# Graph attention over a dense adjacency matrix: where the first tile's attention and the last loop step's work stand, and the place of the last tile's shared gather

## The edit

Three things are moved; the computation is the same.

1. Step 4 attends tile 0 "late": VectorE does its first half behind the search of tile 2 and its second half behind the conversion of chunk 3; TensorE returns the child logits and sends the shares at the end of its step. Steps 5, 6 and 7 then attend tiles 1, 2 and 3 in the ordinary way, and no step attends two.
2. In step 63, VectorE begins with the search of tile 61; the operations of tile 59's attention stand between those of the search. Its two multiplications move into the code behind the loop, behind the conversion of tile 63's last chunk. TensorE sends tile 59's shares last in this step; ScalarE copies the search's begin number ahead of the exponential.
3. GpSimd issues three own gathers of tile 63, then the shared one, then the other two. VectorE adds tile 63's own logits behind the returned ones.

```diff
-    FIRST_STEP = 5
-    DOUBLE_STEPS = (6,)
-    AT_STEP = {5: 0, 6: 2, 7: 3}
+    KEPT = 5
...
+        def is_late(t):
+            return isinstance(t, int) and t == 0
...
 # GpSimd
-            def fetch(t, k):
-                for s in range(OWN):
+            def fetch(k, slots):
+                for s in slots:
...
-                fetch(t, k)
+                early = OWN - 2 if is_last(t) else OWN
+                fetch(k, range(early))
                 fetch_edge(t, k)
+                fetch(k, range(early, OWN))
...
 # ScalarE, step
-                attended, ak, _ = attends(i, r)
+                attended, ak, _ = at(i, r, ATTENDED)
                 listed, fk, _ = at(i, r, LISTED)
-                kept, sk, _ = follows(i, r)
-                if catches_up(i, r):
-                    exponentials(attended - 1, 1 - ak % 2)
-                    keep_out(kept - 1, 1 - sk % 2)
+                kept, sk, _ = at(i, r, KEPT)
...
-                    if q == SCALAR_CHUNKS[0] and is_tile(attended):
+                    if q == SCALAR_CHUNKS[0] and is_last(now):
+                        keep_begin(listed, fk % 2)
+                    if q == SCALAR_CHUNKS[0] and is_tile(attended) and not is_late(attended):
                         exponentials(attended, ak % 2)
-                    if q == SCALAR_CHUNKS[0] and is_tile(listed):
+                    if q == SCALAR_CHUNKS[0] and is_tile(listed) and not is_last(now):
                         keep_begin(listed, fk % 2)
                 if is_tile(listed):
                     keep_record(listed, fk)
                     keep_ends(listed, fk % 2)
+                if is_late(attended):
+                    exponentials(attended, ak % 2)
...
 # VectorE: attend_alone is cut in two behind shift_logits: attend_begin, attend_end
                 if taking:
                     take_surplus(taken_of, tk)
-                    if catches_up(i, r):
-                        make_edge_index(taken_of, tk)
-                        attend_alone(attended - 1, (ak - 1) % LISTS)
...
                 if attending:
                     sum_edge_share(attended, ak % 2)
-                if converting and not is_last(t):
+                if is_late(attended):
+                    attend_begin(attended, ak)
+                if converting:
                     convert(t, b, 2 * n + k // 2, VECTOR_CHUNKS[1:])
+                if is_late(attended):
+                    attend_end(attended, ak)
...
+            def last_step():
+
+                s, u, v, y, z = range(TILES - 5, TILES)
+                landed = 2 * (z // LISTS) + 1
+                find_words(v, 1)
+                take_surplus(u, slots(u))
+                find_codes(v, 1)
+                make_edge_index(u, slots(u))
+                find_first8(v, 1)
+                spread_child_out(s, slots(s), s // LISTS)
+                remove_first8(v, 1)
+                make_to_row(s, slots(s))
+                find_next8(v, 1)
+                add_logits(s, slots(s), s // LISTS)
+                count_surplus(v, 1)
+                mark_lone(v, 1)
+                add_more_logits(s, 1)
+                place_lone(v, 1)
+                split_codes(v, 1, slots(v))
+                join_codes(v)
+                leak_logits(s, 1)
+                make_index(v, slots(v))
+                mask_logits(s, slots(s))
+                convert(z, 1, landed, VECTOR_CHUNKS[0:1])
+                find_max(s, 1)
+                carry_more(v, 1, slots(v))
+                shift_logits(s, 1)
+                compare_ends(v, 1)
+                make_to_edge(v, 1, slots(v))
+                sum_exps(s, 1)
+                invert_sums(s, 1)
+                make_shares(s, 1)
+                pick_shares(s, slots(s))
+                sum_edge_share(s, 1)
...
             convert(z, 1, 2 * (z // LISTS) + 1, VECTOR_CHUNKS[1:])
+            multiply_own(s, slots(s))
+            multiply_edge(s, slots(s))
             carry_more(y, 0, slots(y))
...
-            add_logits(z, slots(z), z // LISTS)
             spread_out(z)
             add_more_logits(z, 1)
+            add_logits(z, slots(z), z // LISTS)
             leak_logits(z, 1)
...
 # TensorE, step
-                if catches_up(i, r):
-                    return_child(attended - 1, (ak - 1) % LISTS)
-                    add_up(added - 1, (dk - 1) % LISTS)
-                    send_shares(attended - 1, (ak - 1) % LISTS)
-                if is_tile(attended):
+                if is_tile(attended) and not is_late(attended):
                     return_child(attended, ak)
                 if is_tile(added):
                     add_up(added, dk)
...
-                if is_tile(attended):
+                if is_tile(attended) and not is_late(attended) and not last:
                     send_shares(attended, ak)
                 if is_tile(packed):
                     pack(packed, nk % 2, (2, 3))
                 if is_tile(listed):
                     record_edges(listed, fk)
+                if is_late(attended):
+                    return_child(attended, ak)
+                if is_late(attended) or last:
+                    send_shares(attended, ak)
```

More of the change, by code:

```diff
@@ L554, in gather @@
                 wait_apart(pool, product_made, t - LISTS + 1)
-                fetch(t, k)
+                early = OWN - 2 if is_last(t) else OWN
+                fetch(k, range(early))
                 fetch_edge(t, k)
+                fetch(k, range(early, OWN))
             for r in range(LISTS):
                 gather(0, r)
-            with pool.Fori(1, TILES // LISTS) as i:
+            with pool.Fori(1, TILES // LISTS - 1) as i:
                 for r in range(LISTS):
                     gather(i, r)
+            for r in range(LISTS):
+                gather(TILES // LISTS - 1, r)
         @block.scalar
@@ L1003, in multiply_edge, with attend_begin @@
                     .then_inc(product_made, 1)
-            def attend_alone(t, k):
+            def attend_begin(t, k):
                 b = k % 2
@@ L1014, in attend_alone, with attend_end @@
                 shift_logits(t, b)
+            def attend_end(t, k):
+                b = k % 2
                 sum_exps(t, b)
@@ L1028, in step @@
                 taken_of, tk, _ = at(i, r, TAKING)
-                attended, ak, before = attends(i, r)
+                attended, ak, before = at(i, r, ATTENDED)
                 b, fb = k % 2, fk % 2
                 converting = is_tile(t) and not (isinstance(t, int) and t < 2)
-                finding, taking, attending = is_tile(listed), is_tile(taken_of), is_tile(attended)
+                finding, taking = is_tile(listed), is_tile(taken_of)
+                attending = is_tile(attended) and not is_late(attended)
                 if taking:
                     take_surplus(taken_of, tk)
-                    if catches_up(i, r):
-                        make_edge_index(taken_of, tk)
-                        attend_alone(attended - 1, (ak - 1) % LISTS)
                 if attending:
                     spread_child_out(attended, ak, before)
-                if taking and not catches_up(i, r):
+                if taking:
                     make_edge_index(taken_of, tk)
@@ L1098, in step, with step_or_last @@
                     multiply_edge(attended, ak)
-            every_step(dve, step)
-            u, v, y, z = range(TILES - 4, TILES)
             def slots(t):
                 return t % LISTS
+            def last_step():
[31 more added lines that the diff above has]
+                sum_edge_share(s, 1)
+            def step_or_last(i, r):
+                if is_last(at(i, r)[0]):
+                    last_step()
+                else:
+                    step(i, r)
+            every_step(dve, step_or_last)
+            s, u, v, y, z = range(TILES - 5, TILES)
             def spread_out(t):
@@ L1449, in step @@
             def step(i, r):
+                last = is_last(at(i, r)[0])
                 packed, nk, _ = at(i, r, PACKED)
                 listed, fk, _ = at(i, r, LISTED)
-                attended, ak, _ = attends(i, r)
-                added, dk, _ = follows(i, r)
-                if catches_up(i, r):
-                    return_child(attended - 1, (ak - 1) % LISTS)
-                    add_up(added - 1, (dk - 1) % LISTS)
-                    send_shares(attended - 1, (ak - 1) % LISTS)
-                if is_tile(attended):
+                attended, ak, _ = at(i, r, ATTENDED)
+                added, dk, _ = at(i, r, SUMMED)
+                if is_tile(attended) and not is_late(attended):
                     return_child(attended, ak)
```

## The program it belongs to

```python
# x: 8192 x 128 f32; adj: 8192 x 8192 of 0.0 and 1.0, density 0.000488281 (about 4 ones in a row)
h  = jnp.maximum(_layernorm(x, axis=-1), 0.0)
wh = jnp.matmul(h, weight).reshape(n, H, OUT_PER_HEAD)          # H = 4, OUT_PER_HEAD = 32
logit_parent = jnp.einsum('nhf,hf->nh', wh, a_src)
logit_child  = jnp.einsum('nhf,hf->nh', wh, a_dst)
e   = jax.nn.leaky_relu(logit_parent[:, None, :] + logit_child[None, :, :], 0.2)
att = jnp.where(adj[..., None] > 0, e, NEG_BIG)
att = jax.nn.softmax(att, axis=1)
return x + jnp.einsum('njh,jhf->nhf', att, wh).reshape(n, -1)
```

## Baseline

| what | value |
|---|---|
| time, median of 3 runs (lowest to highest) | 758.12 us (757.09 to 759.02) |
| the profiled execution's own time | 758.95 us |
| its span in the profile | 757.1 us |
| mean granted clock of TensorE | 0.832 of full speed |
| DVE, PE, ACT, POOL busy | 90%, 74%, 72%, 62% |
| HBM traffic | 406 GB/s over the span; 299.12 MB moved |
| share of "DMA adj_ring<-in_adj_dram" in the chain that ended last | 49% |
| own gathers (L540, POOL) | 320, mean 1241 ns of one |
| shared gathers (L547, POOL) | 64, mean 1054 ns of one |

### One profiled run, no edit

How to read it: one execution, slowest core, us unless ns; L and a number is a source line. 1 busy time by engine, 2 the same in 40 slices (tenths; PEclk the granted TensorE clock), 3 DMA queues, 4 the chain that set the end, 5 groups by cost and what they waited for, 6 DMA issues and landing times.

```text
span 757.1 us, 12731 instructions
## 1 busy us (share of the span) xinstructions
PE 557.3 (74%) x2722; PEld 367.7 (49%) x2757; DVE 679.1 (90%) x2804; ACT 546.7 (72%) x663; POOL 471.3 (62%) x397
## 2 busy tenths in 40 slices
PE   2886668777787777787787778777877677678766
PEld 1752246544455455454454444554454444345445
DVE  8957789989999999899889889999999989998995
ACT  2857857777777787778777777777768777776720
POOL 3003767776777787657666666666656765765573
PEclk9996788878888888878878888878879989987887
DMA  8999999999999999999999999999999999999931
GB/s 325 427 424 424 413 381 411 411 412 414 415 414 416 413 415 413 413 415 415 416 415 415 416 414 415 414 416 417 414 413 419 412 415 414 416 415 414 412 118 30
DMA packets 53318, 299.12 MB, mean 395 GB/s; under 512 B 11072, under 2 KB 12736, under 8 KB 20531
## 3 DMA queue, kind: packets, MB, share of 16 engines
q1 hardware_dynamic: 41010, 281.36, 90.5%
q0 software_dynamic: 12288, 17.55, 6.6%
HBM read 298.78 MB, written 8.52 MB: 406 GB/s over the span
## 4 chain that ended last, share of the span: by engine, by line
DMA 55%; DVE 15%; PE 9%; issue 7%; POOL 7%; ACT 6%; POOLq 1%; SPq 0%; ACTq 0%; DVEq 0%
DMA adj_ring<-in_adj_dram 49%; POOL near_all L540 6%; DMA near_all<-table,edge_index 6%; ACT edge L586 5%; PE words L1401 4%; DVE found L835 2%; DVE edge L793 2%; DVE stats L751 2%; PE summed L1443 1%; DVE work L782 1%; DVE codes_left L850 1%; PE words L1363 1%; DVE found L854 1%; DVE codes L840 1%; ACT edge L592 1%
## 5 line engine op out<-in xcount | busy, mean ns | idle before, releaser
L540 POOL DMA_INDIRECT near_all<-table,index x320 | 397.1, 1241 | 253.7 <-issue 226.1
L1401 PE MATMUL words<-edge,eye_bits 128*128 128x512 bf16 x990 | 269.5, 411 | 7.3 <-issue 4.6
L586 ACT ACTIVATE edge<-adj_ring 128x2048 bf16<-128x2048 f32 x124 | 236.3, 1906 | 32.1 <-DMA adj_ring<-in_adj_dram 27.2
L592 ACT ACTIVATE edge<-edge 128x2048 bf16<-128x2048 bf16 x124 | 236.8, 1910 | 3.9
L793 DVE TENSOR_SCALAR edge<-adj_ring 128x2048 bf16<-128x2048 f32 x132 | 164.1, 1245 | 25.0 <-DMA adj_ring<-in_adj_dram 23.6
L1401 PEld LDWEIGHTS words<-edge,eye_bits 128*128 128x128 bf16 x1024 | 102.6, 114 | 139.4 <-issue 50.2
L1424 PE MATMUL small<-child_more,work 128*128 128x44 f32 x128 | 29.4, 322 | 149.5 <-DVE work L926 149.5
L1443 PE MATMUL summed<-work,eye 128*128 128x128 f32 x640 | 123.5, 364 | 1.0 <-DVE work L1000 1.0
L1443 PEld LDWEIGHTS summed<-work,eye 128*128 128x128 f32 x640 | 114.5, 271 | 1.2 <-DVE work L1000 1.2
L1424 PEld LDWEIGHTS small<-child_more,work 128*128 128x128 f32 x128 | 22.9, 225 | 154.3 <-DVE child_more L920 154.1
L835 DVE MAX8 found<-words 128x8 int32<-128x256 f32 x256 | 91.0, 418 | 6.1 <-PE words L1401 4.7
(11 more groups left out here) (104 smaller groups left out, 772.7 us busy)
## 6 DMA issues: line engine op xcount, KB each, us to landing
adj_ring<-in_adj_dram SPq DMA_DIRECT2D x256, 1024.0 KB, 17.6
near_all<-table,index POOLq DMA_INDIRECT x320
table<-near_all SPq DMA_DIRECT2D x4, 1056.0 KB, 11.6
x_all<-in_x_dram SPq DMA_DIRECT2D x4, 1024.0 KB, 10.2
out_dram<-x_all SPq DMA_DIRECT2D x3, 1024.0 KB, 17.1
near_all<-table,edge_index POOLq DMA_INDIRECT x64, 5.5
out_dram<-x_all SPq DMA_DIRECT2D x1, 512.0 KB, 23.8
out_dram<-x_all SPq DMA_DIRECT2D x1, 256.0 KB, 2.1
```

Source lines behind the costliest of these rows:

```text
L540: pool.indirect_dma_start(near[k][:, s, :], None, table, bass.IndirectOffsetOnAxis(ap=index[k][:, s:s + 1].bitcast(U32), axis=0), bounds_c ...
L586: nc.scalar.activation(edge[b][:, q * CHUNK:(q + 1) * CHUNK], adj_ring[:, b * CHUNKS + q, :], ACT.Sign) \
L592: nc.scalar.activation(edge[b][:, q * CHUNK:(q + 1) * CHUNK], edge[b][:, q * CHUNK:(q + 1) * CHUNK], ACT.Relu).then_inc(edges_by_scalar, 1)
L1401: done = nc.tensor.matmul(words[b][:, h * BANK:(h + 1) * BANK], eye_bits[:, c, :], edge[b][:, at:at + BANK], start=False, stop=(c == BITS ...
```

## Forecast, written ahead of the run

Between the ends the adjacency stream was taken to bound the kernel; 758.1 us plus 0.6 at the start and 1.4 at the end gave 760.1, stated as 760.0 us, range 757.4 to 762.2 us.

## Measured

Run time went up by 0.77%.

| | before | after |
|---|---|---|
| time, median (lowest to highest) | 758.03 us (757.09 to 759.02), 4 runs | 764.02 us (762.63 to 765.56), 4 runs |
| ratio of the times | | 1.0077, 95% interval 1.0062 to 1.0092 |
| the profiled execution's own time, its span | 758.95, 757.1 us | 762.63, 760.8 us |
| mean granted clock of TensorE | 0.832 | 0.867 |

The change costs 6.0 us. The profiled execution after is the fastest of its four and the one before is at the slow end of its own, so the two traces show 3.7 us of the loss.

What follows compares the result with a forecast made beforehand.

Steps and rivals of the forecast that it cites:

- +0.6 us at the start: Around step 4's late attention of tile 0: the stream's pause is moved, not removed, and slightly longer, costing +0.6 us.
- +1.4 us at the end: From step 63 on: net cost of the later child return and shares, after the gain from the shared gather moved forward.
- the pause of the stream: Around the double step near the start, DMA share 0.94 from 110 to 120 us: about 1.3 us lost, all there to win.
- The late attention: Tile 0 attended late in step 4: serial, so that step grows by some 5 us and ring slots are released later.
- its strongest rival: Late attention fits the ring's slack, the 1.3 us pause goes, the tail keeps only earlier gathers: 755.3 us; faster 0.12.
- Tile 62's search: Behind step 63's packing: starts about 3.2 us later than 722.12 us, with the shares sent last.
- TensorE's late start: Step 63: tile 59's child return starts about 2.4 us later than 714.00 us, with all packing of tile 62 behind it.
- sending the shares last: In step 63, tile 59's shares: the other 0.8 us of the 3.2 us delay at tile 62's search.
- From tile 62's search to tile 63's gathers: Behind step 63: of the 3.2 us delay, some 2.5 us reach tile 63's gathers.
- The moved multiplications: Two multiplications of tile 59 moved behind the loop: they fill a wait of 1.2 us and cost nothing.
- The shared gather ahead of the last two own ones: Tile 63's gathers at the end: takes the 1.0 us from 746.80 to 747.84 off the chain.

## Review

### Why the prediction was wrong

The prediction was 760.0 us, in a range of 757.4 to 762.2 us, as the sum of +0.6 us at the start and +1.4 us at the end; measured were 764.02 us against 758.03 us. The direction of the sum and the mechanism at the end were right, the end's size was not: TensorE's work behind its late start was priced at a clock that it did not keep, and part of the delay was taken to vanish ahead of tile 63's gathers, where all of it arrived. The term for the start was wrong too.

**The main cause.** In the last loop step VectorE makes the spread child logits and the row matrix of tile 59 between the operations of tile 61's search instead of ahead of it. TensorE's program has the child return of tile 59 first and the packing of tile 62 behind it. It starts 5.66 us behind tile 62's last conversion instead of 3.03 us, and everything that hangs on tiles 62 and 63 follows; VectorE has nothing that fills the time and waits 2.80 and 1.39 us in this step. With the new last step alone the kernel took 763.75 us against 758.47 us; with the whole change, but those two small operations put ahead of the search, 759.48 us. With only the reading of tile 61's words moved ahead of them in the old kernel, half the delay, it took 760.14 us against 758.19 us.

**The start: taken as +0.6 us, measured as nothing.** The prediction held that the pause of the stream would be moved with tile 0's late attention and grow. It went: the DMA share from 110 to 120 us is 1.00 instead of 0.94, and no pause stands elsewhere in its place (411 GB/s from 80 to 90 us, 408 from 90 to 100). With the new start alone the kernel took 758.34 us against 758.47 us. The late attention was priced about right, at 5 us: from tile 2's search to tile 3's it is 15.17 us after the change and 10.44 us before (13.83 us with the new start alone), and from there to the next search 11.53 instead of 15.70 us. The step that failed is that this delay would hold up the stream. VectorE's conversions came 1.2, 2.1 and 3.5 us later (85.44, 95.48 and 98.89 instead of 84.21, 93.37 and 95.38 us), and the stream kept its pace: the ring had the slack that the prediction named only as its strongest rival. The 1.3 to 1.5 us that the stream gained between 80 and 130 us did not show at the end, and the runs don't tell where they went.

**Tile 62's search: predicted 3.2 us later, measured 4.0.** TensorE's late start was foreseen at 2.4 us and measured as 2.6, and sending the shares last had the other 0.8 us and takes 0.7. The remaining 0.7 us had no term: TensorE's work was priced at the pace of the trace before, and from the child return to the matmul behind packing that records tile 61's edges it took 8.48 instead of 7.81 us. The granted clock from 717 to 720 us was 0.82 before and 0.50 after, from 720 to 722 us 1.00 and 0.58, which are mostly the level of 2.4 GHz before and mostly that of 1.2 GHz after. Before, TensorE had idled 2.74 us and ran at 0.50 only from 715 to 718 us, while it summed tile 58; after, it had idled 4.66 us and ran at 0.50 until 721 us, through that sum and into the packing. The Trainium skill, in "TensorE: Matmul & The Clock Gate", Part 1, says that "the default state is throttled, and activity releases the throttle". The traces here agree: the 0.50 follows TensorE's idling in both, and the clock is 1.00 from 722 to 725 us after sustained packing. In the old kernel with only the words read first, 1.30 us of delay ahead of TensorE became 2.57 us at the search of tile 62.

**Sending the shares last** costs 0.7 us in the trace after: tile 62's search starts 1.02 us behind the start of the record of tile 61's edges instead of 0.31 us, since VectorE waits for the shares. With the shares back in the middle of packing the kernel took 762.32 us against 758.19 us, 4.1 us more instead of 6.0. The trace of that kernel doesn't show this gain: TensorE waits 0.92 us for the shares in the middle of packing, and tile 62's search starts 0.4 us later than in the trace after. What this part is worth in the whole change stays open, between 0.7 us by the trace and about 2 us by the medians. With the child return first and the shares still last, 1.0 us was left in all.

**From tile 62's search to tile 63's gathers: predicted to shrink from 3.2 to 2.5 us, measured to grow from 4.0 to 4.7.** The prediction let 0.7 us vanish on the way without giving a reason; GpSimd's queue, in which the gathers stand back to back in the old trace, would be one. At tile 62 the queue does swallow 0.6 us: its index is made 4.6 us later and its first gather starts 4.0 us later. But tile 63's gathers hang on tile 63's own index, and there the queue had nothing to swallow: the first gather starts 1.36 us behind the start of the operation that makes the index before the change (736.48, 735.12 us) and 1.48 us after it (741.02, 739.54 us). So the index's delay of 4.5 us arrives whole, GpSimd idles 0.84 us ahead of the gather, and this one starts 30.16 us behind tile 62's last conversion instead of 25.51 us. Gathers that stand back to back in the old trace don't show that the queue is a buffer. The 0.6 us on top of the 4.0 come in between the two searches, 0.45 of them a gap ahead of one MAX8 that is in every trace with the new last step and whose cause the runs don't show.

**The moved multiplications cost nothing**, as predicted: from the conversion of tile 63's last chunk to the search of tile 63 it is 3.31 us after the change, with the two multiplications inside, and 3.30 us before.

**The shared gather ahead of the last two own ones: predicted 1.0 us, not shown.** In the trace with this part alone the child return did leave the chain, but the last own gather landed 4.55 us behind its start, where the last shared one had taken 2.80 us. In the full change the child return stayed in the chain: TensorE was still summing tile 62, VectorE waited 2.00 us for the returned logits (751.75 us), and the own rows had landed by the next operation (751.88 us). Alone it gave 757.69 us against 758.47 us, ratio 0.9992 with an interval from 0.9974 to 1.0011, which holds both 1 us and nothing. Set against the trace with the new last step alone, the trace of the full change has the logits 0.9 us sooner, but the medians show nothing (764.02 us against 763.75 us).

Summed from the trace after, behind tile 62's last conversion and against the prediction's terms: +4.0 us instead of +3.2 at tile 62's search, +4.7 instead of +2.5 at tile 63's gathers, +3.6 us instead of +1.4 at the last copy of the result (45.88 against 42.28 us). That the last two differ by 1.1 us, as forecast, is luck of this execution: from tile 63's first gather to the last copy it is 15.72 us there and 16.77 us before, but 17.95 us with the new order of the gathers alone. The difference of the medians is another 2.3 us larger than that of the two traced executions, since the one after is 1.4 us below its median and the one before 0.9 us above. In the trace with the new last step alone, of an execution of 763.35 us, the last copy is 5.0 us later than before (47.23 us).

### What to carry to other kernels

In these traces an engine works through its program in order, so ahead of moving an operation on one engine, look at what stands behind its consumer on the other: a small operation whose consumer is first in TensorE's step holds up all the packing of that step. Price a delay of TensorE with the clock that it will have when it starts late, not with that of the old trace. Don't count on a queue to swallow a delay without looking at how long each entry stood ready before it started. Near the end of this kernel, where little overlaps, each microsecond of such a delay arrived whole or more.

### What the hardware showed that was not expected

- TensorE waiting 1.3 us longer cost 2.6 us at the next hand-over, with a granted clock of 0.50 instead of 0.82 from 717 to 720 us and of 0.74 instead of 1.00 from 720 to 722 us.
- The last indirect gather of the program landed 2.80, 3.09, 3.12 and 3.01 us behind its start in the four traces where it was the shared one, and 4.55, 4.42 and 4.54 us in three of the four traces where it was an own one; in the fourth, that of the kernel after, it had landed after at most 3.4 us. Each fetches one table row a partition. The cause is open.
- A pause of the stream that was worth 1.3 us by its windows vanished without a measurable gain in the kernel's time.
